# Projections of q, k and v: three rounded products each, or one float32 product

## The edit

A projection becomes one product of the float32 normed rows and the float32 weights. The rounded upper parts and the remainders, the instructions that make them, and their semaphores go away. TensorE waits for the loaded weights and for the copied rows instead.

```diff
 
         wqkv = sba("wqkv", [P, NP, QKV])
-        w_hi = sba("w_hi", [P, NP, QKV], F32R)
-        w_lo = sba("w_lo", [P, NP, QKV], F32R)
         wo = sba("wo", [P, NP, C])
         hidden = sba("hidden", [P, T])
         normw = sba("normw", [P, 2, D])
...
         sinw = sba("sinw", [P, TPB, 2, D])
         cost = sba("cost", [P, TPB, D])
         sint = sba("sint", [P, TPB, D])
-        xnT_hi = sba("xnT_hi", [P, T], F32R)
-        xnT_lo = sba("xnT_lo", [P, T], F32R)
+        xnT = sba("xnT", [P, T])
         raw = sba("raw", [P, RAW, TPB, QKV])
         sq = sba("sq", [P, TPB, 2 * P])
         ss = sba("ss", [P, TPB * 4])
...
         s_lnT = [sem("s_lnT_1"), sem("s_lnT_2")]
         s_rows = sem("s_rows")
         s_xnT = sem("s_xnT")
-        s_xlo = sem("s_xlo")
-        s_whi = sem("s_whi")
-        s_wlo = sem("s_wlo")
         s_proj = sem("s_proj")
         s_raw = sem("s_raw")
         s_probA = sem("s_probA")
...
                 ln_stats(0, 0)
                 ln_apply(0, 0, xn)
-                def split_weights(p):
-
-                    dve.wait_ge(s_whi, p + 1)
-                    v.tensor_tensor(out=w_lo[:, p, :], in0=wqkv[:, p, :], in1=w_hi[:, p, :],
-                                    op=ALU.subtract).then_inc(s_wlo, 1)
-
-                def split_normed(b):
-
-                    dve.wait_ge(s_xnT, b + 1)
-                    v.tensor_tensor(out=xnT_lo[:, :], in0=bank_m[:, :], in1=xnT_hi[:, :], op=ALU.subtract).then_inc(s_xlo, 1)
-
-                for p in range(2):
-                    split_weights(p)
-                split_normed(0)
-
-
                 dve.wait_ge(s_tables, 16 * 4)
                 for a in range(2):
                     scale = -(D ** -0.5) if a == 0 else 1.0
...
                         v.reciprocal(rinv[:, 0:2 * TPB].rearrange("p (h q) -> p q h", h=2),
                                      psums[:, 1 - step.parity, :, :]).then_inc(s_rinv, 1)
                     attended(step, -2)
-                    if n + 4 < NP:
-                        split_weights(n + 4)
                     if has_unit(step, -1):
                         wait(dve, s_invw, 64 * (n - 1))
...
                         pick_experts(b)
                     if step.at(3):
                         place_tokens(b)
-                    if step.norm(4):
-                        split_normed(b + 2)
                     peaks(3)
                     probs_out(step, 3)
                     if has_unit(step, 2):
...
                 def normed_out(b):
                     act.wait_ge(s_lnT[0], b + 1)
-                    a.activation(xnT_hi[:, :], bank_m[:, :], ACT.Copy).then_inc(s_xnT, 1)
-
-                act.wait_ge(s_wqkv, 16)
-                for p in range(2):
-                    a.activation(w_hi[:, p, :], wqkv[:, p, :], ACT.Copy).then_inc(s_whi, 1)
+                    a.activation(xnT[:, :], bank_m[:, :], ACT.Copy).then_inc(s_xnT, 1)
+
                 normed_out(0)
-                for p in range(2, NP):
-                    a.activation(w_hi[:, p, :], wqkv[:, p, :], ACT.Copy).then_inc(s_whi, 1)
                 def normed_x2(b):
...
                         if not has_unit(step, 2):
                             return
-                        if i == 0 and n < 5:
-                            pe.wait_ge(s_wlo, n + 3 if n < 4 else NP)
                         if n == -2 and i == 0:
-                            pe.wait_ge(s_xlo, 1)
+                            pe.wait_ge(s_wqkv, 16)
+                            pe.wait_ge(s_xnT, 1)
                         if n < 0:
                             wait(pe, s_raw, 4 * (n + 1) + i + 1 if n > -2 else 0)
                         elif i == 0:
...
                             wait(pe, s_raw, n * 4 + (8 + i))
                         bank = projection_bank(n, i, bank_s, bank_m)
                         tokens, p = slice(i * P, (i + 1) * P), step.pair(2)
-                        t.matmul(bank, xnT_hi[:, tokens], w_hi[:, p, :], start=True, stop=False)
-                        t.matmul(bank, xnT_hi[:, tokens], w_lo[:, p, :], start=False, stop=False)
-                        t.matmul(bank, xnT_lo[:, tokens], w_hi[:, p, :],
-                                 start=False, stop=True).then_inc(s_proj, 1)
+                        t.matmul(bank, xnT[:, tokens], wqkv[:, p, :], start=True, stop=True).then_inc(s_proj, 1)
                     def transposed(q):
...
                         else:
                             if step.norm(4):
-                                wait(pe, s_xlo, b + 3)
+                                wait(pe, s_xnT, b + 3)
                             elif step.at(1):
                                 wait(pe, s_xn2T, b + 1)
                             elif has_unit(step, 2):
```

## What the kernel has to compute

```python
def layer(x, wqkv, wo, q_norm_w, k_norm_w, router_w, router_b, w1, b1, w2, b2):   # x: 8 x 512 x 128, float32
    x = x + attention(layernorm(x), wqkv, wo, q_norm_w, k_norm_w)
    return x + experts(layernorm(x), router_w, router_b, w1, b1, w2, b2)

def attention(x, wqkv, wo, q_norm_w, k_norm_w):       # 16 heads of 64
    qkv = einsum('btc,oc->bto', x, wqkv)              # the projections of q, k and v
    q, k, v = split(qkv, 3)                           # then to heads
    q, k = rope(rmsnorm(q, q_norm_w)), rope(rmsnorm(k, k_norm_w))
    attn = softmax(causal(q @ k.T * 64 ** -0.5))
    return einsum('bte,ce->btc', attn @ v, wo)

def experts(x, ...):                                  # 16 experts, top 2, capacity 640 tokens
    ...                                               # route, gelu(x @ w1 + b1) @ w2 + b2, weigh, add
```

## The kernel as it stood

| what | value |
|---|---|
| median of 3 runs | 1079.31 us (1078.87 to 1079.51) |
| profiled execution | 1078.8 us |
| its span | 1077.1 us |
| TensorE busy | 968.3 us (90%) |
| weight loads busy | 683.0 us (63%) |
| VectorE busy | 765.2 us (71%) |
| ScalarE busy | 693.3 us (64%) |
| GpSimd busy | 711.6 us (66%) |

### Profiler output for the unedited kernel

One profiled execution on the slowest core, in us unless ns is written; L12 is line 12 of the kernel. 1 busy time (PEld: TensorE's weight loads), 2 busy tenths in 40 slices (PEclk: granted clock), 3 DMA queues, 4 the chain that ended last, 5 costly groups with the idle time before them and its releaser, 6 DMA issues. The chain is left out here.

```text
span 1077.1 us, 19914 instructions
## 1 busy us (share of the span) xinstructions
PE 968.3 (90%) x6464; PEld 683.0 (63%) x6464; DVE 765.2 (71%) x2235; ACT 693.3 (64%) x1738; POOL 711.6 (66%) x614
## 2 busy tenths in 40 slices
PE   3869999999999999999999999999998719999970
PEld 2546676667666766666676667666765518889870
DVE  4658878887887888879878887887788324344425
ACT  4558868786888688767858786888687204333323
POOL 4747767787778778877877777778678031445560
PEclk8789999999999999999999999999999858999995
DMA  4940000000001000000100000101000012333428
GB/s 150 325 147 21 31 21 21 24 26 29 26 26 36 19 32 26 26 28 24 38 29 26 24 25 28 26 26 37 21 30 31 24 32 65 110 101 118 126 67 239
DMA packets 68377, 60.85 MB, mean 56 GB/s; under 512 B 11143, under 2 KB 54446, under 8 KB 68032
## 3 DMA queue, kind: packets, MB, share of 16 engines
q1 hardware_dynamic: 63680, 52.12, 16.0%
q0 software_dynamic: 4608, 7.62, 2.1%
HBM read 40.26 MB, written 21.31 MB: 57 GB/s over the span
## 5 line engine op out<-in xcount | busy, mean ns | idle before, releaser
L620 DVE CUSTOM_DVE_ANT_0 bank_s<-bank_s,hidden 128x128 f32<-128x128 f32 (+3 forms) x512 | 239.3, 509 | 93.9 <-PE bank_s L856 93.3
L734 ACT ACTIVATE prob<-bank_s,negm 128x128 f32<-128x128 f32 (+3 forms) x512 | 263.7, 524 | 11.1 <-DVE negm L620 11.1
L451 POOL TENSOR_TENSOR swp<-sc,sinw 128x512 f32<-128x512 f32 x128 | 162.3, 1290 | 106.5 <-DVE sc L686 106.5
L856 PE MATMUL bank_s<-qkT 64*128 64x128 f32 (+3 forms) x1024 | 208.9, 485 | 0.0
L430 POOL TENSOR_TENSOR rot<-rot,swp 128x512 f32<-128x512 f32 x128 | 171.8, 1362 | 45.5 <-DVE rot L648 44.1
L897 PE MATMUL bank_t<-ident,prob 128*128 128x128 f32 x1280 | 190.4, 280 | 7.0 <-DVE probT L599 6.4
L444 POOL TENSOR_TENSOR rstd<-ssv,half 128x16 f32<-128x16 f32 x64 | 186.9, 2920 | 5.0
L757 ACT ACTIVATE raw<-bank_m 128x384 f32<-128x384 f32 x248 | 121.6, 490 | 97.8 <-PE bank_m L878 97.7
L897 PEld LDWEIGHTS bank_t<-ident,prob 128*128 128x128 f32 x1280 | 143.7, 142 | 38.2 <-DVE probT L599 20.4
L918 PE MATMUL bank_o<-probT,raw 128*64 128x512 f32 (+3 forms) x1024 | 155.4, 446 | 9.0 <-DVE outT L609 7.2
L918 PEld LDWEIGHTS bank_o<-probT,raw 128*64 128x64 f32 x1024 | 69.3, 139 | 109.1 <-issue 91.4
(11 more groups left out here) (126 smaller groups left out, 1611.5 us busy)
## 6 DMA issues: line engine op xcount, KB each, us to landing
invT<-inverse SPq DMA_DIRECT2D x128, 128.0 KB, 2.8
w<-in_w SPq DMA_DIRECT2D x32, 256.0 KB, 2.9
packed<-empty SPq DMA_DIRECT2D x10, 516.0 KB, 5.8
xe<-packed SPq DMA_DIRECT2D x16, 322.5 KB, 4.2
results<-empty SPq DMA_DIRECT2D x8, 512.0 KB, 6.7
inverse<-rinvT SPq DMA_DIRECT2D x256, 1.0 KB
rows<-results SPq DMA_DIRECT2D x16, 256.0 KB, 5.2
x<-in_x SPq DMA_DIRECT2D x8, 256.0 KB, 2.8
```

What stands on the lines that cost most here:

```text
L451: last = g.tensor_tensor(out=dst[:, :, :, lo:lo + D // 2], in0=src[:, :, :, hi:hi + D // 2], in1=tab[:, :, None, lo:lo + D // 2].to_broadc ...
L620: v.tensor_tensor_reduce(out=bank_s[:, q % 2, h, 0:(q + 1) * P], in0=bank_s[:, q % 2, h, 0:(q + 1) * P], in1=hidden[:, T - (q + 1) * P:T], ...
L734: return a.activation(prob_tile(h, q), bank_s[:, q % 2, h, 0:(q + 1) * P], ACT.Exp, scale=-1.0, bias=negm[:, q, h:h + 1], accum_out=psums[ ...
L856: last = t.matmul(bank_s[:, q % 2, h, 0:keys], qkT[D * h:D * h + D, par, 0, q * P:keys], qkT[D * h:D * h + D, par, 1, 0:keys], start=True, ...
```

## On the chip

Run time went up by 2.1%.

The changed kernel took 1102.19 us (median, 1099.76 to 1102.91) against 1079.13 us: a ratio of 1.0209, 95% interval 1.0196 to 1.0222. It is slower by 23 us; 1088 us was forecast, with 1101 us as the upper end.

A forecast was written before the change was run, and what follows sets the result against it. The prediction took TensorE to bound the steady attention. From 1079.3 us it added 12 us for longer projections and subtracted 3 us for the start, giving 1088 us, range 1073 to 1101.

The forecast's parts named there:

- Direction: Whole kernel: slower, chance 0.68 (same 0.14, faster 0.18); one float32 product saves TensorE nothing against three rounded ones.
- Length of the float32 product: Each projection on TensorE: 0.66 us for 384 float32 columns, 0.71 to 0.76 us with the change between groups.
- change of group: TensorE between product groups: 0.05 to 0.10 us on top of each float32 product, estimated from the first rounded product.
- The difference per projection: Attention, 248 projections: 0.02 to 0.13 us more each, taken as 0.05 us as waits absorb some; 12 us.
- What bounds the kernel: Steady attention, 400 to 600 us: TensorE bounds, busy 199.08 of 200 us; VectorE 166.75, ScalarE 152.01.
- The start: Before TensorE is full: removed weight and row remainders and rounded copies save an estimated 3 us.
- The other side: Projections: no float32-to-rounded change cost, 0.66 us against 0.69, 7 us less over 248; kernel 1069 us; faster had chance 0.18.

## Review

### Why the prediction was wrong in its size

The main cause: one float32 product of 384 columns takes longer on TensorE than the three rounded products that it replaces, and most of it reaches the end. A float32 column costs 3.9 times a rounded one (0.221 us for 128 columns against 0.17 us for 384), so one product is worth nearly four rounded ones, not three; from its start to that of the next operation it took 0.74 to 0.84 us, three rounded ones mostly 0.63 to 0.72 us. ScalarE's copy of a projection, which waits for the whole product, starts 0.95 us after the projection's start instead of 0.82 us. With the remainders left out and three rounded products kept, the kernel took 1077.5 us, the same as before the change within the measurement (1078.3 us, measured beside it); with the float32 product it took 1102.2 us.

- **Direction.** Right. That a single float32 instruction saves TensorE nothing against three rounded ones was read from two rows, and it held.
- **Length of the float32 product.** Right in three of four places: forecast 0.71 to 0.76 us with the change of group, measured 0.75, 0.75 and mostly 0.74 us for the first, third and fourth projection of a step, but 0.84 us for the second.
- **The difference per projection: the step that failed.** The forecast took 0.05 us out of an allowed 0.02 to 0.13, on the ground that some of the loss would fall into waits that were there already. At the values of the last unit 25.0 us had come together over 248 projections, 0.10 us each, so 12 us were forecast and 25 measured. The forecast's own upper bound of 0.13 us would have given 1108 us, above the 1101 us at which its range ended. Two things were missed. First, the operations in front of a projection got longer without being edited: the 32 products of the output projection ran 7.15 us instead of 7.07 before the next projection began, and eight transposes 0.87 us instead of 0.80; in front of the fourth projections that makes about 3 us in all. The extra 0.10 us of the first rounded product, which the forecast read as a price of the change of group, had thus been mostly offset: the group in front gave way 0.07 to 0.08 us sooner. Second, the waits absorbed little. The distances inside a step grew by 0.44 us, about 27 us in 62 steps, and only some 4 us of that fell into other waits; the wait for ScalarE's copy passed the loss on. A step's four projections go through one bank, and the second and third start only when ScalarE has copied out the one before. That copy started 0.12 to 0.13 us later after the projection's start, and the next projection moved by as much: the distances grew from 1.375 and 1.365 us to 1.493 us.
- **What bounds the kernel.** Half right. TensorE was busy 199.08 of 200 us, and the forecast took that for the only limit. With ScalarE's copy cut from 384 to 256 columns and every product kept, the changed kernel took 1093.9 us, 8.2 us less, while TensorE was still shown as busy 200.00 of 200 us. The wait of this loop sits inside what the profile counts as busy.
- **The start.** Missed. The forecast gave 3 us for the removed remainders. With them removed alone the values of the first unit started 0.7 us earlier, and by the fourth unit 0.1 us later than before; the whole kernel gained 0.8 us by the medians, which is not distinguishable from nothing. In the changed kernel the first projection started 0.8 us earlier (10.45 us instead of 11.22), yet the values of the first unit started 1.8 us later. Between 30 and 40 us, where the granted clock was 0.50 in both kernels, the lower of its two levels (1.2 GHz), after TensorE had stood idle for over 9 us, the first two projections of the first step of scores stood 2.23 us apart instead of 1.88.
- **The other side.** The forecast's way to a faster kernel was that going from float32 to rounded operands costs 0.1 us which an all-float32 order would save. The rows show no such saving: between 110 and 800 us no float32 projection gave way in less than 0.74 us.

What stays open: how much of the 23 us would be left without the loop. The two distances that go by the copy grew by 0.25 of the 0.44 us a step, so more than half of the loss came in through them. With the shorter copy in the changed kernel they fell again by 0.09 and 0.04 us, and then the copy no longer came last in the second of them. The same short copy was not tried in the kernel before, where the rows show the loop closed too.

### What to carry to other kernels

Price a float32 product by its columns, from rows of the same trace (3.9 times a rounded one here), and then compare whole groups from the start of the operation in front to the start of the one behind: three rounded products beat one float32 product here, and a fourth would not (1112.5 us against 1102.2 us). Where several groups share one bank, look at when the copy starts after the product, since a later start of the copy was passed on in full here, 0.12 to 0.13 us of it at two places in each step. A busy share near 100% of TensorE does not prove that TensorE sets the pace; a change of the other engine's part of the loop tests it.

### What the hardware showed that was not expected

How soon a group gives way depends on the kind of product that follows: eight transposes took 0.87 us from their first start to the start of a float32 product, and mostly 0.79 us to that of a rounded one. What TensorE does in that 0.08 us is not shown by the records.

A projection of 384 columns gave way after 0.84 us where 256-column scores followed and after 0.74 us where 384-column scores did. In the first place the weights of the projection were loaded at its very start (257.24 us both), in the second 0.11 us ahead of it (267.39 and 267.50 us). The number of columns of the scores is not what sets the two apart: in 12 of 53 steps the projection in front of the 384-column scores had its weights loaded only 0.02 to 0.03 us ahead and gave way after 0.82 us. With ScalarE's copy cut to 256 columns the weights of the projection in front of the 256-column scores were loaded 0.02 us ahead, and it gave way after 0.825 us instead of 0.843. So the time goes with the weight load; that nothing else moves with it was not tried.
